# Turning normalised tokens by a matmul with [identity | ones] in a fused attention and expert kernel

**Trace summary.** How to read it: one execution, slowest core, us unless ns; L and a number is a source line. 1 busy time by engine, 2 the same in 40 slices (tenths; PEclk the granted TensorE clock), 3 DMA queues, 4 the chain that set the end, 5 groups by cost and what they waited for, 6 DMA issues and landing times.

```text
span 364.4 us, 9318 instructions
## 1 busy us (share of the span) xinstructions
PE 296.8 (81%) x2146; PEld 240.0 (66%) x2147; DVE 294.5 (81%) x974; ACT 247.2 (68%) x746; POOL 217.3 (60%) x290
## 2 busy tenths in 40 slices
PE   0375879999999998899989743999999999999800
PEld 0364762312688776777767622999999999999800
DVE  6787749999679887888878974049999999999995
ACT  5388670000688788777887545799999999999400
POOL 7677541080726766567656850077777778777781
PEclk9999899999999999999999755799999999999965
DMA  7994420201010000000610000091111112011112
GB/s 221 290 426 102 53 49 3 43 2 43 0 41 6 1 3 0 0 0 0 208 39 0 1 0 3 27 405 63 32 33 29 29 29 57 29 29 29 32 54 58
DMA packets 22495, 22.48 MB, mean 62 GB/s; under 512 B 5983, under 2 KB 19895, under 8 KB 22071
## 3 DMA queue, kind: packets, MB, share of 16 engines
q1 hardware_dynamic: 22041, 21.83, 20.3%
q10 hardware_dynamic: 432, 0.39, 0.4%
HBM read 12.28 MB, written 4.82 MB: 47 GB/s over the span
## 4 chain that ended last, share of the span: by engine, by line
PE 56%; DVE 15%; issue 9%; ACT 8%; POOL 3%; DMA 2%; ACTq 1%; DVEq 1%; POOLq 1%; SPq 0%
PE PS L1082 17%; PE PS L1105 16%; PE PS L985 8%; PE PS L965 5%; ACT WH L875 3%; PE PS L966 3%; ACT prb L860 2%; DVE dif L619 2%; POOL rstd L340 2%; PE PS L1020 2%; DVE stats L514 2%; DVE slot_b L643 2%; PE PS L1026 2%; PE PS L1025 2%; DMA ROWS<-em_dram 2%
## 5 line engine op out<-in xcount | busy, mean ns | idle before, releaser
L985 PEld LDWEIGHTS PS<-WH,prb 128*128 128x128 f32 x512 | 65.9, 194 | 21.4 <-issue 12.9
L985 PE MATMUL PS<-WH,prb 128*128 (+1 forms) x512 | 66.4, 273 | 9.7 <-ACT prb L860 9.6
L1082 PE MATMUL PS<-WH,ROWS 128*128 (+1 forms) x512 | 70.4, 282 | 2.1 <-ACT ROWS L893 2.1
L1082 PEld LDWEIGHTS PS<-WH,ROWS 128*128 128x128 f32 x512 | 64.6, 198 | 2.6 <-issue 2.3
L619 DVE TENSOR_TENSOR dif<-lre,PS 128x512 f32<-128x512 f32 x64 | 43.7, 683 | 16.9 <-ACT lre L855 16.4
L855 ACT ACTIVATE lre<-PS 128x512 f32<-128x512 f32 x64 | 38.7, 605 | 24.9 <-PE PS L1020 22.2
L340 POOL TENSOR_TENSOR rstd<-rstd,neg_half 128x4 f32<-128x4 f32 x48 | 50.6, 1054 | 4.0
L893 ACT ACTIVATE ROWS<-LM 128x258 f32 x128 | 47.5, 434 | 0.9 <-issue 0.8
L754 DVE SCALAR_TENSOR_TENSOR dif<-slot_b,mv,gammab 128x128 f32<-128x128 f32 x64 | 40.3, 688 | 5.0 <-POOL rstd L340 5.0
L860 ACT ACTIVATE prb<-dif 128x512 f32<-128x512 f32 x64 | 40.8, 637 | 2.0 <-DVE dif L619 1.9
L571 DVE TENSOR_REDUCE mx<-PS 128x512 f32 (+1 forms) x64 | 38.4, 678 | 3.5 <-PE PS L966 3.5
(11 more groups left out here) (140 smaller groups left out, 591.5 us busy)
## 6 DMA issues: line engine op xcount, KB each, us to landing
out<-elu SPq DMA_DIRECT2D x16, 256.0 KB, 2.3
ROWS<-mix_dram SPq DMA_DIRECT2D x1, 3072.0 KB, 13.2
LX<-ROWS SPq DMA_DIRECT2D x1, 2048.0 KB, 15.9
LM<-ROWS SPq DMA_DIRECT2D x1, 2048.0 KB, 13.5
LM<-in_L_ffn_W SPq DMA_DIRECT2D x1, 1024.0 KB
ROWS<-in_L_ffn_W SPq DMA_DIRECT2D x2, 512.0 KB
ROWS<-mix_dram SPq DMA_DIRECT2D x2, 512.0 KB, 4.5
ROWS<-prb SPq DMA_DIRECT2D x1, 768.0 KB
```

The lines of the kernel that those rows point to most:

```text
L985: last = nc.tensor.matmul(PS[:, bank, o:o + AVW], prb[:, k % 2, h * P:h * P + P], v, start=True, stop=True)
L1082: last = nc.tensor.matmul(PS[:, k, m * P:m * P + P], w1s[:, q, k, j, c * P:c * P + P], zt, start=True, stop=True)
```

**Starting point.**

| what | value |
|---|---|
| time, median of 3 executions | 366.92 us (366.4 to 367.94) |
| profiled execution | span 364.4 us from the first to the last instruction (its own time is recorded by the span alone) |
| TensorE (PE) busy | 296.8 us, 81% |
| VectorE (DVE) busy | 294.5 us, 81% |
| ScalarE (ACT) busy | 247.2 us, 68% |
| GpSimd (POOL) busy | 217.3 us, 60% |
| mean granted TensorE clock | 0.936 of full speed |

**Computes.**

```python
x = x + gat(layernorm(x), adj)            # 64 batches x 128 tokens x 128 features, 4 heads
z = layernorm(x)                          # the second normalisation
logits = mean(z, axis=tokens) @ Wr + br   # one row of 8 per batch; softmax, rescale, softmax, top 2
y = w[0] * expert[i0](z) + w[1] * expert[i1](z)   # per batch, 128 -> 256 -> 128, exact gelu
x = x + layernorm(y + z) * gamma + beta
```

**Patch.** The four transposes of a group become four matmuls with `ident_one`, the identity with a column of ones behind it, so that column 128 of each result is the token sum. Two blocks lie in bank 6 and two in bank 7, in every group. ScalarE copies all four with one instruction of 4 x 129 columns, without accumulator; in the last group it still copies block by block. The sum lands in column 128 of the batch's slot in `WH`, and the router's matmul reads it there with a stride. `x_ze` counts groups instead of blocks.

```diff
@@ -76,7 +76,8 @@
 
         LX = sb("LX", [P, NB * P], BF16)
         LM = sb("LM", [P, NB * P], BF16)
-        ident = sb("ident", [P, P])
+        ident_one = sb("ident_one", [P, P + 1])
+        ident = ident_one[:, 0:P]
         identb = sb("identb", [P, P], BF16)
         ident4 = sb("ident4", [P, 512], BF16)
         mask4 = sb("mask4", [P, 512], BF16)
@@ -103,7 +104,6 @@
         hexp = sb("hexp", [P, 2, 512])
         elu = sb("elu", [P, 2, 512])
         zs = sb("zs", [P, 2, 512])
-        zsum = sb("zsum", [P, NB])
 
         parts = elu[:, 0, 0:PARTS * P].bitcast(BF16).rearrange("p (n c) -> p n c", c=P)
         srow = zs[:, :, :].rearrange("p a b -> p (a b)")[:, 0:5 * P].rearrange("p (n c) -> p n c", c=P)
@@ -241,6 +241,14 @@
 
             return prb[:, k, :] if k < 2 else hexp[:, k - 2, :]
 
+        def turned(half):
+
+            return PS[:, 6 + half, 0:2 * (P + 1)].rearrange("p (k c) -> p k c", c=P + 1)
+
+        def kept_z(b, count):
+
+            return WH[:, at(b, WHC, count)].rearrange("p (n c) -> p n c", c=WHC)[:, :, 0:P + 1]
+
         def heads(tile, b, count, lo, hi):
 
             v = tile[:, at(b, WHC, count)].rearrange("p (n c) -> p n c", c=COLS)
@@ -482,6 +490,7 @@
 
             nc.vector.memset(ROWS[:, NB * 128:NB * 256].bitcast(U32), 0).then_inc(zeroed, 1)
             nc.vector.memset(ones[:, :], 1.0).then_inc(ones_set, 1)
+            nc.vector.memset(ident_one[:, P:P + 1], 1.0).then_inc(ones_set, 1)
             nc.vector.memset(WH[:, NB * WHC:], 0.0).then_inc(ones_set, 1)
 
             dve.wait_ge(ld_w, 32)
@@ -492,13 +501,13 @@
                 link(nc.vector.tensor_tensor(tv[:, s], wv[:, :, 0:HS], av[:, :, s, :], ALU.mult))
                 nc.vector.tensor_reduce(wv[:, :, HS + 1 - s:HS + 2 - s], tv[:, s], AX.X, ALU.add).then_inc(wx_ready, 1)
             dve.wait_ge(ld_c, 48)
-            nc.vector.tensor_copy(identb[:, :], ident[:, :]).then_inc(consts, 1)
+            nc.vector.tensor_copy(identb[:, :], ident).then_inc(consts, 1)
             nc.vector.tensor_copy(onehot[:, :], onehotf[:, :]).then_inc(hot_cast, 1)
 
             def scores_constants():
 
                 nc.vector.tensor_copy(ident4[:, :].rearrange("p (r c) -> p r c", c=P),
-                                      ident[:, :].unsqueeze(1).to_broadcast([P, 4, P])).then_inc(consts, 1)
+                                      ident.unsqueeze(1).to_broadcast([P, 4, P])).then_inc(consts, 1)
                 nc.vector.tensor_copy(sel_ej[:, :], selectf[:, :]).then_inc(consts, 1)
                 dve.wait_ge(ld_adj, 16)
                 link(nc.vector.tensor_copy(maskf[:, :], adji[:, :]))
@@ -795,7 +804,7 @@
 
         @block.scalar
         def _(act):
-            act.dma_start(ident[:, :], ident_c).then_inc(ld_c, 16)
+            act.dma_start(ident, ident_c).then_inc(ld_c, 16)
             act.dma_start(selectf[:, :], select_c).then_inc(ld_c, 16)
             act.dma_start(onehotf[:, :], onehot_c).then_inc(ld_c, 16)
             nc.scalar.preload_act_table(ACT.Exp)
@@ -867,14 +876,16 @@
 
                         g = n - 4
                         final = isinstance(g, int) and g == GROUPS - 1
-                        if not final:
+                        if final:
+                            for j in range(GRP):
+                                act.wait_ge(last_zt, j + 1)
+                                nc.scalar.activation(kept_z(g * GRP + j, 1)[:, 0, :], PS[:, j, 0:P + 1],
+                                                     ACT.Identity).then_inc(x_ze, 1)
+                        else:
                             wait(act, x_zt, g + 1)
-                        for j in range(GRP):
-                            if final:
-                                act.wait_ge(last_zt, j + 1)
-                            nc.scalar.activation(WH[:, bass.ds((g * GRP + j) * WHC, P)],
-                                                 PS[:, j, 0:P] if final else PS[:, 6 + q, j * P:j * P + P],
-                                                 ACT.Identity, accum_out=zsum[:, bass.ds(g * GRP + j, 1)]).then_inc(x_ze, 1)
+                            z4 = PS[:, 6:8, 0:2 * (P + 1)].rearrange("p h (k c) -> p h k c", c=P + 1)
+                            nc.scalar.activation(kept_z(g * GRP, GRP).rearrange("p (h k) c -> p h k c", k=2), z4,
+                                                 ACT.Identity).then_inc(x_ze, 1)
 
             groups(act, x_step, 0, GROUPS, 6, 5)
 
@@ -926,7 +937,7 @@
                     wait(pe, a_xT, n - 2)
                     for k in range(GRP):
                         last = nc.tensor.transpose(PS[:, 1 - q, k * P:k * P + P], slot_a[:, 1 - q, k * P:k * P + P],
-                                                   ident[:, :])
+                                                   ident)
                     last.then_inc(a_xnT, 1)
                 if due(n - 2):
                     g = n - 2
@@ -974,7 +985,7 @@
 
             pe.wait_ge(ej_lx[0], 32 * PARTS)
             pe.wait_ge(em_rows[0], 16 * 2)
-            pe.wait_ge(ones_set, 2)
+            pe.wait_ge(ones_set, 3)
             pe.wait_ge(t_mx, NB - 3)
 
             def attend(b, k, half, bank):
@@ -993,12 +1004,14 @@
                     pe.wait_ge(b1_laid, 1)
                     for k in range(GRP):
                         pe.wait_ge(last_z, k + 1)
-                        nc.tensor.transpose(PS[:, k, 0:P], zs[:, r, k * P:k * P + P], ident[:, :]).then_inc(last_zt, 1)
+                        nc.tensor.matmul(PS[:, k, 0:P + 1], zs[:, r, k * P:k * P + P], ident_one[:, :],
+                                         start=True, stop=True).then_inc(last_zt, 1)
                     return
                 wait(pe, x_z, 2 * (g + 1))
-                wait(pe, x_ze, GRP * (g - 1))
+                wait(pe, x_ze, g)
                 for k in range(GRP):
-                    last = nc.tensor.transpose(PS[:, 6 + r, k * P:k * P + P], zs[:, r, k * P:k * P + P], ident[:, :])
+                    last = nc.tensor.matmul(turned(k // 2)[:, k % 2, :], zs[:, r, k * P:k * P + P], ident_one[:, :],
+                                            start=True, stop=True)
                 last.then_inc(x_zt, 1)
 
             def x_step(n, q):
@@ -1039,8 +1052,9 @@
             groups(pe, x_step, 0, GROUPS, 6, 5)
 
 
-            pe.wait_ge(x_ze, NB)
-            nc.tensor.matmul(PS[0:NB, 0, 0:E], zsum[:, :], wrt[:, :], start=True, stop=True).then_inc(r_mm, 1)
+            pe.wait_ge(x_ze, GROUPS - 1 + GRP)
+            zsum = WH[:, 0:NB * WHC].rearrange("p (n c) -> p n c", c=WHC)[:, :, P]
+            nc.tensor.matmul(PS[0:NB, 0, 0:E], zsum, wrt[:, :], start=True, stop=True).then_inc(r_mm, 1)
             pe.wait_ge(r_sub, 2)
             nc.tensor.matmul(PS[0:NB, 1, 0:E], ones[0:NB, 0:NB], rt[:, 2, :], start=True, stop=True).then_inc(r_mm, 1)
```

**Outcome.** Run time went down by 1.1%.

| | before | after |
|---|---|---|
| time, median of 4 executions each | 366.99 us | 362.81 us (362.44 to 363.18) |
| ratio after / before | | 0.9889, 95% interval 0.987 to 0.9907 |
| profiled execution: time, span | span 364.4 us | 363.17 us, span 361.3 us |
| TensorE, ScalarE busy | 296.8, 247.2 us | 303.6, 238.0 us |
| first matmul of the router | 217.58 us | 213.51 us |

The kernel became 1.1% faster, 4.18 us; 1.5 us had been forecast. TensorE is busy 6.8 us longer, ScalarE 9.2 us shorter. In the profiled executions the router starts 4.1 us earlier, and from there to the end they take 1.0 us longer.

A forecast was written before the change was run, and what follows sets the result against it. The prediction took no single engine as saturated in the attention stage, but a loop over TensorE, VectorE and ScalarE. A net 0.1 us per group over 15 groups, 1.5 us off 366.9 us, gave 365.4 us, range 361.8 to 369.2.

The forecast's parts named there:

- TensorE's extra: Attention stage, per group: four transposes as float32 matmuls hold TensorE 0.89 us instead of 0.43 us, a loss of 0.46 us.
- A cap near 5 us: Attention stage, 15 groups: if TensorE becomes the bound, its idle 0.8 us minus 0.46 us per group limits the gain.
- The strongest way to the other side: Attention loop: TensorE's 0.46 us enters whole, ScalarE's saving lands in idle time, a third absorbed: 371.4 us; slower had chance 0.23.
- ScalarE's saving: Attention stage, per group: one copy of 0.60 us replaces four copies with accumulator reads of 1.00 us, gaining 0.4 us.
- the late score matmul: Attention stage: the turning delays L1020, which releases ScalarE's next relu copy; passed on whole, loss and saving cancel.
- 0.1 us net per group: Attention stage: gain taken per group after ScalarE's saving and the delay passed on, 1.5 us in all.
- 15 equal groups: Attention stage: the per-group gain was summed over 15 groups; the last group was taken to lose and gain about 0.2 us.

**Why the forecast had the direction right and the gain too small.**

**The main cause.** ScalarE's copies were a link of the ring, the chain of waits from step to step, that sets the pace of the attention stage, and TensorE's turning, in the kernel before, was not. The copies fell from 1.00 to 0.49 us per group and the step followed, while the turning's 0.46 us more came through with only 0.07 to 0.08 us. Steps of the steady stretch, by the starts of one activation ten steps apart, with each kernel's median time:

| TensorE turns by | ScalarE copies by | step | time |
|---|---|---|---|
| transposes, 0.43 us | four copies with accumulator, 1.00 us (before) | 7.47 us | 366.99 us |
| matmuls, 0.89 us | four copies with accumulator, 1.00 us | 7.54 us | 368.75 us |
| transposes, 0.43 us | one copy, 0.48 us | 6.92 us | 361.37 us |
| matmuls, 0.89 us | four copies without accumulator, 0.63 us | 7.18 us | 365.05 us |
| matmuls, 0.89 us | one copy, 0.49 us (after) | 7.00 us | 362.81 us |
| matmuls, 0.89 us | one copy, done twice, 0.98 us | 7.49 us | 368.3 us |

(The four kernels that are neither before nor after were timed on a chip where the kernel before took 367.44 us.)

With the matmuls, the step follows ScalarE's time almost one for one: 0.36 us from the accumulator reads and 0.18 us from merging four instructions, against 0.37 and 0.14 us by the trace. TensorE's 0.46 us costs 0.07 to 0.08 us with either way of copying.

**What was right.** The direction, and TensorE's extra, 0.46 us forecast and 0.46 us measured (0.89 against 0.43). A cap near 5 us had been named for the gain, if TensorE's idle time took up its extra work; the 4.18 us measured lie under it, but in part by chance: the cap counted 15 groups of 0.34 us, where ten steps gave 0.47 us each. The strongest way to the other side, TensorE's extra whole in the ring and ScalarE's saving lost, was put at 371.4 us, above the forecast's own range; with the matmuls and the old copies the kernel took 368.75 us, and the steady step grew by 0.07 us.

**Where it failed: how much of the late score matmul is passed on.** The turning stands right ahead of the attend and score matmuls that release ScalarE's next relu copy. From this place the forecast let 0.3 of the 0.46 us reach ScalarE, so that little was left of its saving of 0.4 us: "I take 0.1 us net per group". Measured were 0.07 to 0.08 us passed on and 0.47 us net per step. The place was read rightly; whether the ring passes there was not asked. In the steady steps of the kernel before it does not: it leaves TensorE ahead of the turning and goes over VectorE (`dif`, `slot_a`, `slot_b`) to `hexp`, an exponent on ScalarE two activations behind that relu copy, then over the copies back to TensorE. `hexp` waited 0.23 to 0.33 us for `slot_b`, as in the timeline:

```profile
202.04 0.62 ACT L860 ACTIVATE prb<-dif 128x512 f32<-128x512 f32 x1
202.89 0.63 ACT L865 ACTIVATE hexp<-slot_b 128x512 f32<-128x512 f32 x1 [0.23 <-DVE slot_b L643]
```

From start to start `hexp` came 0.85 us here, and 0.93 us a step earlier, after the activation ahead of it; in the changed kernel, where it has nothing to wait for, 0.52 us (191.23 and 191.75 us). So the relu copy ahead of them could be 0.33 to 0.41 us later at no cost. Of the 0.46 us that leaves 0.09 us (an estimate from these starts), and 0.07 to 0.08 us were measured. With the matmuls and the old copies `hexp` no longer waits, and the ring runs through the turning (L1015) and that relu copy in every steady step. From its chain of waits, 175 to 183 us:

```profile
179.36 0.89 PE PS L1015 x8
...
181.35 0.02 ACT lre L865
...
182.37 0.11 ACT hexp L875
```

The first two groups that are turned show the other case. There `hexp` had no wait in the kernel before either, and the chain of waits of that kernel runs through the transposes (120 to 130 us):

```profile
125.63 0.44 PE PS L1001 x4
```

There the extra is passed on whole. From the first `hexp` behind a turning to the next, before, with the matmuls and the old copies, and after (their ends, 128.17, 129.58 and 128.73 us, are the first of the ten steady steps):

```profile
121.16 0.62 ACT L865 ACTIVATE hexp<-slot_b 128x512 f32<-128x512 f32 x1
...
122.12 0.62 ACT L875 ACTIVATE hexp<-slot_b 128x512 f32<-128x512 f32 x1
...
121.81 0.62 ACT L874 ACTIVATE hexp<-slot_b 128x512 f32<-128x512 f32 x1
```

That is 7.01, 7.46 and 6.92 us: 0.45 us more by the matmuls, and a net gain of 0.09 us, as forecast. So the forecast's 0.1 us fits this step, and not the ten steady ones. TensorE's wait for the exponent `prb` is not what took up the extra. In the steady steps it fell to 0.45 us, from between 0.79 and 0.88 us, but in the first two groups TensorE waited 0.36 and 0.45 us with either turning, and the extra was passed on all the same.

**A smaller error: the copy's size.** Its cost was taken as the listed duration of a 512-column activation, 0.60 us. From start to start it is 0.49 us. The gain of ScalarE was 0.51 us instead of 0.40 us; the trace of the kernel before had this already, with a relu copy at 189.49 us and the next activation at 189.97 us. This is 0.11 of the 0.37 us that the forecast missed per step; the rest is what was passed on.

**The sum.** 15 equal groups were counted. Steady steps are ten, worth 4.69 us. In the first two turned groups 0.36 us was lost (0.45 us at the first turning, where no copy had been saved yet, less the 0.09 us): the changed kernel was 0.20 us late ahead of the first turning and 0.56 us two groups later. (The 0.20 us is no more than profiles differ by there: the same `hexp` starts between 114.73 and 115.28 us in the six.) The stretch from the last full step to the router is the same, 14.69 and 14.75 us. So the router starts 4.07 us earlier (0.20 + 0.36 - 4.69 + 0.06).

**A reading that would have been wrong.** After the change the chain of waits is all TensorE, and the windows show TensorE busy 30.00 of 30.00 us:

```profile
132.50:162.50 30.00, 30.00 (x227) 24.70 (x226) 26.46 (x80) 22.53 (x42) 21.08 (x27) 1.00 0.00 1
```

The columns are the window, its length, busy time of PE, PEld, DVE, ACT and POOL with counts, granted clock, DMA share and GB/s. One would say that TensorE is now the limit and that each transpose saved pays. With the transposes put back, 0.46 us of TensorE work per group bought 0.08 us per steady step and 0.9 us once, in the first two turned groups; the time was 361.37 us. A listed matmul lasts 0.27 us where the next starts after 0.11 us, so short waits vanish under the tail of the one before. One trace of it remains: the attend matmuls that follow the exponent take 1.01 us in the chain where their like take 0.84 us. So TensorE has about 0.17 us to spare in a step of 7.00 us (an estimate from these two): it is not the limit, but it is close to being one.

The Trainium skill, Perfetto Trace Analysis, section "Identifying the Most-Contended Engine", says that matmul busy share is not a good measure of how close TensorE is to its peak, and this case agrees (30.00 of 30.00 us, and 0.08 us for 0.46 us). The same page, section "Transposes", asks that transposes be done as such and not as standard matmuls; here the matmul is indeed 0.46 us dearer on TensorE per group, and the change still gains 1.1%, because it takes 0.51 us from ScalarE's link.

**Left open.** What would set the step below 6.92 us was not tested. One part of the change is in the changed kernel and in all four variants of it, and was not isolated: every group uses both banks, so that a turning has to wait for the copy of the group before. In the steady step shown that copy had ended 2.7 us earlier. Once, behind the last scores, the turning did wait for it, 2.5 us, but the chain there runs on VectorE, and that stretch grew by 0.06 us only.

**What to carry to other kernels.**

Where engines wait for each other in turn, follow the chain of a steady step first. Work taken off a link of the chain shortens the step. Work put on a branch beside it costs nothing until the wait is used up at which the branch meets the chain, and from there on all of it; that the engine with the added work waits somewhere isn't enough. Take start-to-start times from the timeline, not listed durations, for back-to-back instructions. A chain on one engine with a busy share of 100% isn't proof of a limit: take work off that engine and see whether the step follows.

**What the runs showed of the hardware.**

The granted clock of TensorE in the expert stage differed between the profiles, and with it the time from the router to the end. While the router runs, TensorE is nearly idle, and the clock stands at 0.50 of full speed, 1.2 GHz, when the expert stage begins; it returns to 1.00, 2.4 GHz, some time into that stage. When it returns differed between the profiles, in two kinds:

| profile | first expert matmul to full clock | router to the end |
|---|---|---|
| before | 6.7 us | 146.8 us |
| four copies without accumulator | 6.8 us | 147.1 us |
| after | 11.9 us | 147.8 us |
| matmuls with the old copies | 11.6 us | 147.8 us |
| transposes with one copy | 11.8 us | 148.1 us |
| copy done twice | 11.8 us | 148.1 us |

(The moment of the rise is worked out from the mean clock of the one-microsecond window that holds it.) About 5 us more at half clock goes with 0.7 to 1.3 us more to the end. In windows of 2 us of the changed kernel, columns as above:

```profile
220.00:222.00 2.00, 0.56 (x3) 0.59 (x3) 0.82 (x4) 1.53 (x5) 0.00 (x0) 0.50 0.00 0
...
230.00:232.00 2.00, 2.00 (x11) 2.00 (x10) 0.00 (x0) 0.53 (x2) 0.00 (x0) 0.50 0.08 16
...
234.00:236.00 2.00, 2.00 (x21) 2.00 (x20) 0.00 (x0) 1.79 (x7) 0.60 (x1) 1.00 1.21 463
```

TensorE is busy for the whole of 222 to 232 us at half clock, with 11 matmul records in the last 2 us; at full clock it does 21. That the length of the low stretch causes the difference was not tested by itself: it is read from six profiles, one of each kernel. Nor is it shown for the medians: the two profiled spans differ by 3.1 us, the medians by 4.18 us.
